# One-core audio tower (patch tokens, attention, mixture of experts): two low parts moved to GpSimd, expert slots by a scan and written as whole numbers, gate transposes moved from the convolution to the opening of the expert blocks

## The edit

- The low part of the third piece of the convolution's input (`dsf_l`, 128x1024) and of the weights of product 2 (`wu12_l[:, 1]`, 128x1536) are subtracted on GpSimd, ahead of its wait for the slots, and no longer on VectorE behind the slots.
- The starts of the experts' ranges (`bst`) come from a running sum of the block counts, less the counts, in place of a product with a triangle of ones and a reduction. The triangle's load goes.
- The last reduction writes the slots as int32; the cast behind it goes. The ends `bend` are by then at hand.
- The transposes of the gates move behind `shared_down(0, 0)`, into banks 0 and 1 (before 4 and 3); ScalarE copies them out behind the last tanh, ahead of the copy of the two opening blocks, and the first two up products wait for both copies.
- Semaphores of each head (`sub0` to `sub3` and so on) are counted on one semaphore each; the order of the work that they order stays.

```diff
@@ -101,7 +101,7 @@
 M_ORDER = (1, 2, 0, 3)
 M_BANK = [{1: 0, 2: 1, 0: 2, 3: 3}, {1: 4, 2: 6, 0: 7, 3: 5}]
-G_BANK = (4, 3)
+G_BANK = (0, 1)
 PAIRS = {1: (0, NP), 0: (1, NP), 2: (0, NP - 1)}
 
...
@@ -234,12 +233,10 @@
         over = sb("over", [P, E, NT])
         nblk = sb("nblk", [P, E])
-        ahead = sb("ahead", [P, E, E])
         bst = sb("bst", [P, E])
         bend = sb("bend", [P, E])
         place = sb("place", [P, NT, E])
         placed = sb("placed", [P, TOP, NT, E])
-        slot_f = sb("slot_f", [P, TOP * NT])
         slot = sb("slot", [P, TOP * NT], I32)
         past = sb("past", [1, NB, E])
@@ -378,7 +375,7 @@
             sp.dma_start(wqkvo_s[:], wqkvo).then_inc(S("ld_qkvo"), 16)
             sp.dma_start(rows_s[:, R_TOK + 1:, :], rows[:, R_TOK + 1:, :]).then_inc(S("ld_cst"), 16)
-            for dst, src in ((cols_s, cols), (tri_s, tri), (upper_s, upper)):
+            for dst, src in ((cols_s, cols), (upper_s, upper)):
                 sp.dma_start(dst[:], src).then_inc(S("ld_cst"), 16)
             sp.dma_start(wu12[:, 0], wsh1[:, 1]).then_inc(S("ld_mid"), 16)
...
@@ -490,6 +487,12 @@
             pool.wait_ge(S("wu_h_done"), 3)
             pool.tensor_tensor(wu12_l[:, 0], wu12[:, 0], wu_h[:, 1], ALU.subtract).then_inc(S("wu1_l"), 1)
+            pool.wait_ge(S("wu_h_done"), 4)
+            pool.tensor_tensor(wu12_l[:, 1], wu12[:, 1], wu_h[:, 2], ALU.subtract).then_inc(S("wu2_l"), 1)
+            pool.wait_ge(S("dsf_form"), 3)
+            pool.wait_ge(S("dsf_h"), 3)
+            sl = dsf_range(M_ORDER[2])
+            pool.tensor_tensor(dsf_l[:, sl], dsf[:, sl], dsf_h[:, sl], ALU.subtract).then_inc(S("dsf_l_rows"), 1)
             pool.wait_ge(S("xs_zero"), 32)
             pool.wait_ge(S("id_done"), 1)
...
@@ -653,8 +656,8 @@
 
 
-            pe.wait_ge(S("sub2"), 1)
-            pe.wait_ge(S("inv3"), 1)
+            pe.wait_ge(S("sub_done"), 3)
+            pe.wait_ge(S("inv_done"), 4)
 
             def context_transposes(k):
@@ -737,7 +740,7 @@
                     pe.wait_ge(S("tb_done"), j - NU + 1)
                 elif j < 2:
-                    pe.wait_ge(S("uv_done"), HC - 1)
+                    pe.wait_ge(S("gT_done"), TOP)
                 else:
                     pe.wait_ge(S("y0_done"), HC)
@@ -760,8 +763,7 @@
 
                 pe.wait_ge(S("gates_done"), 1)
-                pe.wait_ge(S("c1_done"), 2)
-                pe.wait_ge(S("y1_done"), 1)
+                pe.wait_ge(S("uv_done"), HC - 1)
                 for hf in (1, 0):
                     for i in TILES[hf]:
@@ -783,7 +785,10 @@
             def with_low(c, m, last=False):
 
-                pe.wait_ge(S("dsf_l"), {1: 1, 2: 2}.get(m, 3))
+                if m in (0, 3):
+                    pe.wait_ge(S("dsf_l_rows"), 1)
+                else:
+                    pe.wait_ge(S("dsf_l"), m)
                 product(c, m, 1, last)
 
@@ -837,14 +842,8 @@
                 for m, done in zip(M_ORDER, ("c1_done", "uv_done", "y0_done", "y1_done")):
                     pe.wait_ge(S(done), c - 1)
-                    if c == 2 and m == 3:
-                        pe.wait_ge(S("gT_done"), 1)
-                    if c == 3 and m == 1:
-                        pe.wait_ge(S("gT_done"), 2)
                     for part in range(3):
                         product(c, m, part, part == 2)
-                    if c == 2 and m == 2:
-                        gate_transposes()
 
             def second_bias(tiles):
@@ -870,6 +869,7 @@
             residual(Z_BANKS[0], x3, TILES[0])
             shared_down(0, 0)
+            gate_transposes()
             block_x(0)
             block_x(1)
...
@@ -1071,8 +1071,6 @@
             tanh(0)
             first_sum(2)
-            for hf in (1, 0):
-                gates_in_rows(hf)
             tanh(1)
             first_sum(3)
@@ -1103,6 +1101,8 @@
 
             tanh(3)
+            for hf in (1, 0):
+                gates_in_rows(hf)
             blocks_x()
             block_exp(0)
...
@@ -1329,22 +1329,19 @@
 
             dve.wait_ge(S("count_mm"), 1)
+            dve.wait_ge(S("pool_cst"), 4)
             counts = ps[5][:, 0:(NT + 1) * E].rearrange("p (i e) -> p i e", e=E)
             link(V.tensor_tensor(over[:], counts[:, NT, :].rearrange("p (e o) -> p e o", o=1).broadcast_to([P, E, NT]),
                                  iota[:, IOTA_P:IOTA_P + NT].rearrange("p (o k) -> p o k", o=1).broadcast_to([P, E, NT]), ALU.is_gt))
             link(V.tensor_reduce(nblk[:], over[:], AX.X, ALU.add))
-            link(V.tensor_tensor(ahead[:], tri_s[:], nblk[:].rearrange("p (o f) -> p o f", o=1).broadcast_to([P, E, E]), ALU.mult))
-            link(V.tensor_reduce(bst[:], ahead[:], AX.X, ALU.add))
+            link(V.tensor_tensor_scan(bend[:], nblk[:], zero_s[:, 0:E], 0.0, ALU.add, ALU.add))
+            link(V.tensor_tensor(bst[:], bend[:], nblk[:], ALU.subtract))
             link(V.scalar_tensor_tensor(place[:], bst[:].rearrange("p (o e) -> p o e", o=1).broadcast_to([P, NT, E]), float(P),
                                         counts[:, 0:NT, :], ALU.mult, ALU.add))
             link(V.tensor_tensor(placed[:].rearrange("p k i e -> p k (i e)"), pick[:].rearrange("p k i e -> p k (i e)"),
                                  place[:].rearrange("p (o i) e -> p o (i e)", o=1).broadcast_to([P, TOP, NT * E]), ALU.mult))
-            link(V.tensor_reduce(slot_f[:], placed[:].rearrange("p k i e -> p (k i) e"), AX.X, ALU.add))
-            V.tensor_copy(slot[:], slot_f[:]).then_inc(S("slot_done"), 1)
-            low_part(2)
-            dve.wait_ge(S("wu_h_done"), 4)
-            V.tensor_tensor(wu12_l[:, 1], wu12[:, 1], wu_h[:, 2], ALU.subtract).then_inc(S("wu2_l"), 1)
-            link(V.tensor_tensor(bend[0:1], bst[0:1], nblk[0:1], ALU.add))
+            with nc.allow_low_precision(reason="whole numbers"):
+                V.tensor_reduce(slot[:], placed[:].rearrange("p k i e -> p (k i) e"), AX.X, ALU.add).then_inc(S("slot_done"), 1)
             link(V.tensor_tensor(past[:], bend[0:1].rearrange("p (o e) -> p o e", o=1).broadcast_to([1, NB, E]),
                                  iota[0:1, IOTA_B:IOTA_B + NB].rearrange("p (j o) -> p j o", o=1).broadcast_to([1, NB, E]), ALU.is_le))
@@ -1366,6 +1363,8 @@
 
                 dve.wait_ge(S("a2_done"), c + 1)
+                if c == 0:
+                    dve.wait_ge(S("dsf_l_rows"), 1)
 
                 t_ap = tsh[:, c, :].rearrange("p (i h b) -> p i h b", h=2, b=B)
...
```

More of the change, by code:

```diff
@@ L119, in conv_pieces, with build @@
     return out
-def build(nc, xT, wtok, wqkvo, wrc1, wrc2, wsh1, wsh2, wexp, b2sh, cols, rows, brow, ident, tri, upper, spare_ids, out):
+def build(nc, xT, wtok, wqkvo, wrc1, wrc2, wsh1, wsh2, wexp, b2sh, cols, rows, brow, ident, upper, spare_ids, out):
     with ExitStack() as ctx:
@@ L160, in build @@
         spare_id = sb("spare_id", [P, NB, XW - D])
-        tri_s = sb("tri_s", [P, E, E])
         tsh = raw[:, 0:HC * N].rearrange("p (c n) -> p c n", c=HC)
@@ L469, in _ @@
                     add_weights(1)
-                pool.wait_ge(S(f"exp{hd}"), 1)
+                pool.wait_ge(S("exp_done"), hd + 1)
                 pool.wait_ge(S("v_done"), 2 * (hd // 2) + 2)
                 product_pv(pool, hd).then_inc(S(f"pv{hd}"), 1)
-            pool.wait_ge(S("ld_cst"), 16 * 4)
+            pool.wait_ge(S("ld_cst"), 16 * 3)
             pool.wait_ge(S("tok_mm"), len(GROUPS))
@@ L646, in _ @@
             contexts(0)
-            pe.wait_ge(S("sub1"), 1)
+            pe.wait_ge(S("sub_done"), 2)
             contexts(3)
@@ L975, in exps @@
             def exps(hd):
-                act.wait_ge(S(f"sub{hd}"), 1)
+                act.wait_ge(S("sub_done"), hd + 1)
                 A(weight(hd), sd[:, hd, :].rearrange("p (r s) -> p r s", s=T), ACT.Exp, scale=float(DH) ** -0.5)\
-                    .then_inc(S(f"exp{hd}"), 1)
+                    .then_inc(S("exp_done"), 1)
             exps(0)
-            act.wait_ge(S("ld_cst"), 16 * 4)
+            act.wait_ge(S("ld_cst"), 16 * 3)
             A(hcol[:], cols_s[:, C_SH1:C_SH1 + HC], ACT.Copy, scale=0.5).then_inc(S("hcol_done"), 1)
@@ L1193, in softmax_in @@
                                 smx[:, h, :].rearrange("p (r o) -> p r o", o=1).broadcast_to([P, T, T]),
-                                ALU.subtract).then_inc(S(f"sub{h}"), 1)
+                                ALU.subtract).then_inc(S("sub_done"), 1)
             def denominator(h):
-                dve.wait_ge(S(f"exp{h}"), 1)
+                dve.wait_ge(S("exp_done"), h + 1)
                 link(V.tensor_reduce(sden[:, h, :], weight(h), AX.X, ALU.add))
-                V.reciprocal(sden[:, h, :], sden[:, h, :]).then_inc(S(f"inv{h}"), 1)
+                V.reciprocal(sden[:, h, :], sden[:, h, :]).then_inc(S("inv_done"), 1)
             def context(h):
-                dve.wait_ge(S(f"inv{h}"), 1)
+                dve.wait_ge(S("inv_done"), h + 1)
```

(11 more changed lines are left out.)

## What the kernel has to compute

```python
h = tok(x)                                   # (64, 14, 128)
h = h + attn(layernorm(h))                   # softmax over 14 positions, then a layernorm
xn = layernorm(h)
# feed-forward of xn
rc = conv1d(gelu(conv1d(xn, rc_w1, 3 taps)), rc_w2, 3 taps)      # logits of 10 experts
vals, idx = top_k(logits, 2); gates = zeros(N, 10).at[idx].set(softmax(vals))
y  = sum_e gates[:, e] * (elu(xn @ e_w1[e] + e_b1[e]) @ e_w2[e] + e_b2[e])
sh = conv1d(silu(conv1d(xn, sh_w1, 9 taps)), sh_w2, 1 tap)
z  = layernorm(xn + y + sh) * ln_g + ln_b
out = h + z
```

## Baseline

| | |
|---|---|
| runs, us | 161.57, 162.85, 163.33; median 162.85 |
| the profiled execution | 162.22 us, span 160.4 us, granted clock 0.998 |
| busy over the span | PE 152.4 us (95%), DVE 129.0 (80%), POOL 87.1 (54%), ACT 78.2 (49%) |
| chain that ended last | PE 59%, DVE 11%, DMA 11%, POOL 9%, issue 4%, ACT 2% |
| of it, slot chain of DVE (L1333 to L1343) | 72.35 to 74.57 us of the span |
| of it, 14 scatters of POOL (L499) | 75.46 to 92.59, then 2.26 of the last scatter's transfer and 2.04 of the load of `xb` |
| POOL before its scatters | 58.43 to 61.90 one subtraction of 128x1536 (L492), then idle for 13.6 |
| last products of the convolution on PE (L716) | begin 94.43, 0.72 long; one residual product follows |
| last tanh on ACT (L1056) | 95.84 to 96.79 |
| copy of the two opening blocks on ACT (L1083) | 97.43 to 97.81 |
| first up product of the blocks (L744) | issued from 97.88 |

### Its profile

The page is one execution under the profiler, slowest core; times in us unless marked ns, Lnnn a source line. Parts: engine busy times, 40 slices in busy tenths (PEclk is TensorE's granted clock), DMA queues, the critical chain, the costliest instruction groups (busy, mean ns, idle before and its releaser), DMA issues.

```text
span 160.4 us, 3076 instructions
## 1 busy us (share of the span) xinstructions
PE 152.4 (95%) x1015; PEld 134.8 (84%) x1015; DVE 129.0 (80%) x349; ACT 78.2 (49%) x195; POOL 87.1 (54%) x77
## 2 busy tenths in 40 slices
PE   7999899999999999999999999999999999999970
PEld 2698689899985658889899988999999999989830
DVE  0068999979998999889977766999999999892591
ACT  2322847201035778952034315677777777841040
POOL 1063799999999684001777721056454455542050
PEclk9999999999999999999999999999999999999999
DMA  5999999965960000000189119999999994001504
GB/s 151 292 410 403 280 232 228 204 101 97 173 123 2 0 0 6 0 0 0 49 272 349 59 55 267 380 406 370 310 332 310 304 313 163 33 33 33 216 0 114
DMA packets 19697, 28.35 MB, mean 177 GB/s; under 512 B 4982, under 2 KB 14337, under 8 KB 19682
## 3 DMA queue, kind: packets, MB, share of 16 engines
q1 hardware_dynamic: 17062, 21.47, 42.4%
q0 software_dynamic: 1696, 5.52, 14.7%
q10 hardware_dynamic: 924, 1.17, 2.6%
HBM read 19.73 MB, written 5.28 MB: 156 GB/s over the span
## 4 chain that ended last, share of the span: by engine, by line
PE 59%; DVE 11%; DMA 11%; POOL 9%; issue 4%; ACT 2%; SPq 1%; DVEq 0%; POOLq 0%
PE psum L627 13%; PE psum L756 13%; PE psum L744 12%; POOL xs_rows L499 8%; PE psum L558 5%; DMA xT_s<-xT 4%; PE psum L716 3%; PE psum L535 3%; DMA wring<-ys_rows 2%; PE psum L552 2%; DMA ys_rows<-yb,xid 2%; DVE stats L1145 2%; PE psum L731 2%; DVE raw L1290 1%; DMA xs_rows<-xT_s,slot 1%
## 5 line engine op out<-in xcount | busy, mean ns | idle before, releaser
L509 POOL DMA_INDIRECT ys_rows<-yb,xid x22 | 21.5, 977 | 25.8 <-ACT yb L1102 18.2
L1092 ACT ACTIVATE wu<-psum,wring 128x128 f32<-128x128 f32 x92 | 26.0, 371 | 9.5 <-PE psum L744 9.5
L1412 DVE SCALAR_TENSOR_TENSOR tb<-psum,wring,wu 128x128 f32<-128x128 f32 x92 | 25.9, 344 | 0.8
L756 PE MATMUL psum<-wring,tb 128*128 128x128 f32 x184 | 24.8, 278 | 0.1
L744 PE MATMUL psum<-xTb,wring 128*128 128x128 f32 x184 | 24.3, 275 | 0.0
L499 POOL DMA_INDIRECT xs_rows<-xT_s,slot x14 | 14.1, 1009 | 17.5 <-DVE slot L1343 13.6
L756 PEld LDWEIGHTS psum<-wring,tb 128*128 128x128 f32 x184 | 22.3, 191 | 0.6 <-DVE tb L1412 0.3
L744 PEld LDWEIGHTS psum<-xTb,wring 128*128 128x128 f32 x184 | 22.4, 192 | 0.5 <-issue 0.5
L627 PE MATMUL psum<-prod,ident_s 128*128 128x196 f32 (+1 forms) x120 | 21.6, 341 | 0.0
L627 PEld LDWEIGHTS psum<-prod,ident_s 128*128 128x128 f32 x120 | 21.1, 190 | 0.0
L360 POOL TENSOR_TENSOR prod<-es,vt 128x3136 f32<-128x3136 f32 x3 | 19.3, 6513 | 0.0
(11 more groups left out here) (183 smaller groups left out, 277.6 us busy)
## 6 DMA issues: line engine op xcount, KB each, us to landing
wring<-wexp SPq DMA_DIRECT2D x23, 514.0 KB, 4.8
wu<-raw POOLq DMA_DIRECT2D x2, 1536.0 KB, 11.5
raw<-wsh SPq DMA_DIRECT2D x2, 768.0 KB, 8.9
xs_rows<-zero_s SPq DMA_DIRECT2D x1, 1472.0 KB, 15.0
ys_rows<-zero_s SPq DMA_DIRECT2D x1, 896.0 KB, 17.1
xT_s<-xT SPq DMA_DIRECT2D x2, 384.0 KB, 5.8
wu<-wsh SPq DMA_DIRECT2D x1, 768.0 KB, 6.9
xb<-xs_rows SPq DMA_DIRECT2D x1, 585.0 KB, 6.1
```

The lines of the kernel that those rows point to most:

```text
L509: pool.indirect_dma_start(ys_dram, bass.IndirectOffsetOnAxis(ap=xid[:, j:j + 1], axis=0), yb[:, j % NY, :], None)\
L756: ins = mm(ps[Y_BANK][:, 0:D], tb[:, j % NTT, c, :], wring[:, j % NR, W2 + c * P:W2 + (c + 1) * P], start=(c == 0), stop=(c == HC - 1))
L1092: ins = A(eb[:, j % NEB, c, :], ps[U_BANKS[j % NU]][:, c * P:(c + 1) * P], ACT.Exp, bias=wring[:, j % NR, B1 + c:B1 + c + 1])
L1412: ins = V.scalar_tensor_tensor(tb[:, j % NTT, c, :], ps[U_BANKS[j % NU]][:, c * P:(c + 1) * P], wring[:, j % NR, B1 + c:B1 + c + 1], eb[:, ...
```

## Measured

Slower: a run takes 4.6% more time than it did.

| | before | after |
|---|---|---|
| median of 10 runs, us | 161.81 (160.88 to 163.36) | 169.33 (168.33 to 171.12) |
| ratio | 1 | 1.0464, 95% interval 1.0418 to 1.0511 |
| profiled execution: span, us | 160.4 | 168.0 |
| granted clock over the span | 0.998 | 0.966 |

The changed kernel is 4.6% slower. The page of the profile after: busy time by engine, and the span in 40 slices of 4.2 us.

The account below looks back on a forecast made before the run. TensorE's own thread was to bind at the opening block: rows about 0.8 us earlier, but that lost in front of TensorE and ScalarE, so 0 to 0.3 us faster; likeliest 162.6 us, range 161.3 to 163.5.

Parts of the forecast that it names:

- GpSimd has the idle time for both subtractions: Transfer thread before the opening block: GpSimd was said to have idle time for both moved low-part subtractions; no cost was given.
- shorter slot chain: Chain from counts to slots: no cast of 0.17 with its link, scan saving about 0.1; 0.3 us together.
- faster first scatters: First two GpSimd scatters, without VectorE's long subtraction beside them: about 0.27 us back each.
- TensorE's thread now binds: At the opening block: TensorE's own work, gate transposes included, reaches the block's transpose at about 96.8, after the rows.
- the 96.1 that was predicted: Load of the sorted rows before the opening block: they should land about 0.8 us earlier, near 96.1.
- the first up product didn't move: First up product stays near 97.9, the 0.8 us being lost in front of TensorE and ScalarE, which empties the gate banks.
- The way to the other side: Late gate transposes and copies before the opening block move it back by up to 1.03 us: 163.9 us, no chance given.

## Afterwards

### Why the prediction was wrong

The prediction was 162.6 us, 0 to 0.3 us below the 162.85 that three runs of the kernel before had given; ten runs of it gave 161.81, so 162.6 would have been 0.5% above them, and that difference of base is small beside the miss. The changed kernel took 169.33 us in place of 161.81, 4.6% more. The main cause is one instruction: the 128x1536 subtraction of the weights' low part, moved to GpSimd at 61.78 us of the span. It and a VectorE subtraction of two SBUF operands didn't run at once. VectorE's took 4.43 us in place of about 1.2; TensorE then waited 3.37 us for its result, and was granted half its clock for the next 10 us. That move alone, made in the kernel before, took 170.02 us (167.74 to 171.17), 1.0477 of it; with that move alone undone in the changed kernel, 1.0106 was left.

**"GpSimd has the idle time for both subtractions": the step that failed.** The idle time was there: GpSimd stood still for 13.6 us. What wasn't asked is what VectorE does in that time. The prediction put the moved work at nothing, as GpSimd stood idle there, but VectorE's steps from 61.6 on were on the chain of waits, and they read both operands from SBUF. The trace of before held one hint of it: of two VectorE steps of equal size in a row, both with two SBUF operands, the first took 1.29 us with its start beside the end of a GpSimd subtraction (58.43 to 61.90), the second 1.15. What didn't wait there were instructions with a PSUM operand: the three that form `xl` from PSUM (two of 128x256 and one of 128x384) ran from 59.42 to 60.57, wholly within that GpSimd subtraction, and took 1.15 us together. In the changed kernel they did the same.

The lengths fit turns of whole instructions. The first VectorE step ended at about 62.8; GpSimd's subtraction took 4.40 us in place of 3.47, so about 0.9 longer, and ended at 66.18; the second VectorE step, the subtraction, ended at 67.19, 1.0 us behind that. So 4.43 us is what was left of GpSimd's 3.47 and then VectorE's own 1.0. Cut into four quarters, the same GpSimd work let VectorE in between: its longest subtraction was 2.03 us. The Trainium skill says in "SBUF — State Buffer", section "Who interferes with whom", that a VectorE instruction with two SBUF inputs contends with a GpSimd instruction that reads SBUF. Of the two, its section "SBUF: two separate sides" says, the one that starts first gets the shared ports for the whole instruction and the other blocks. The traces here agree, with the 4.43 us of the uncut subtraction and the 2.03 us beside the quarters.

**The second cost, that of the clock, wasn't in the prediction at all.** It is the larger one. TensorE idled from 64.94 to 68.32 and was granted 0.50 (1.2 GHz) from 68 to 78 us; the stretch from its first low product to the counts took 11.47 us in place of 7.15, 4.32 more. With 13 filler products in TensorE's wait, and the other low part put back on VectorE, the clock stayed at 2.4 GHz, that stretch took 7.15 us again, and the kernel took 1.0187 of before (1.0131 to 1.0242): so about 2.8% of the time, or 4.5 us, hung on the clock, and about 3 us on the late low part. With the fillers and nothing put back it took 1.0252 (1.0183 to 1.0321), already clear of the 1.0464 of the change.

**The third cost shows only once the clock holds.** The other moved subtraction (128x1024, 2.4 us on GpSimd) meets a 128x70 step of the router chain, the bias on the logits, two SBUF operands: 1.62 us in place of 0.23. In the changed kernel the slow clock hides it, as the step comes later. With the weights' part put back it shows in the trace: the stretch from the first low product to the counts took 8.55 us in place of 7.15. That kernel took 1.0106 of before (1.0034 to 1.0178), against 1.0036 (0.9995 to 1.0077) with both put back; the 1.4 us on that stretch are shown, their price in the whole time only likely, as the intervals overlap.

**The shorter slot chain and faster first scatters: right in kind, the scatters half the size.** The chain on the counts was to give 0.3 us and gave 0.38. The first two scatters were to give 0.27 each, 0.54 in all; they took 1.15 and 0.99 us in place of 1.23 each, and the whole stretch of scatters gave 0.28. What went with a long scatter was how much of a VectorE subtraction with two SBUF operands was still to run when it began, not the length of that subtraction: with 0.24 and 0.36 us to go they took 1.23, and with 0.77 to go, in the kernel with the weights' part put back, 1.77, where most take 0.96. In the changed kernel a 128x70 step of VectorE still ran beside the first. This is read from the traces and was not tested by a run of its own. Both terms are small beside the loss.

**"TensorE's thread now binds": wrong for the changed kernel.** There TensorE was through with the gate transposes at 103.95 and waited 0.78 us for the rows. With both low parts back on VectorE it was through at 96.36 and waited 0.70 us for the rows, which landed at 97.02 and not at the 96.1 that was predicted, since the last transfer and the load took 5.1 us together in place of 4.3. That the first up product didn't move (97.99, before 97.88) was foretold, but for another reason, so it was luck. In the changed kernel the two took 5.3 us, which is the last 1.0 us of its loss. Why that transfer varies between 2.26 and 3.41 us from kernel to kernel is open.

**The way to the other side was sought in the wrong place.** It was said to be late gate copies, with 163.9 us. In the changed kernel they held nothing up: 103.55 to 104.57, with the rows at 104.68. Only with the GpSimd subtraction cut in quarters, where TensorE's thread did come last, did the opening blocks' copy wait for them, by about 0.2 us (an estimate). The prediction looked for a loss where the change was visible on the path and not where it had called it free.

### What to carry to other kernels

Before moving a subtraction or any other elementwise work to an idle GpSimd, list the VectorE instructions that will run beside it and see whether they read two operands from SBUF: each may wait for the whole GpSimd instruction, however small it is (a step of 0.23 us took 1.62 here). Those that read one operand from PSUM stayed clear of it here. If such work must go there, the traces suggest (no run tried it) a place beside VectorE instructions with a PSUM operand or in VectorE's own idle time; cutting it in pieces bounds each wait but taxes every instruction in turn. And where TensorE comes to wait, count the clock too: here it cost more than the wait, and 13 filler products took that part away.

### What the runs showed of the hardware

- VectorE with two SBUF operands and GpSimd took turns by whole instructions: 4.43 us for a 128x960 subtraction that takes 1.15 alone, and 1.62 us for a 128x70 step that takes 0.23.
- It works the other way too: a scatter of GpSimd that began with 0.77 us of such a VectorE subtraction still to run took 1.77 us, with 0.24 to run 1.23, and most take 0.96.
- With the GpSimd work in quarters both engines paid: 1.95 us for each VectorE subtraction and 1.9 us for each quarter, against 1.16 and 0.87 undisturbed.
- After an idle stretch of 3.37 us TensorE was granted 0.50 of its clock for some 10 us, though it was busy throughout them. With the one move alone, after one of 3.40 us, it was for about 7 us, and with the quarters, after one of 2.61 us, for about 3.4 us.
- A scan over 128x10 took 0.18 us, and a reduction that writes int32 0.30, as long as the one that wrote float32.
